# A bound on the row gathers of a graph layer: indices over N - 1 passed over silently

**Profiler page.** How to read it: one execution, slowest core, us unless ns; L and a number is a source line. 1 busy time by engine, 2 the same in 40 slices (tenths; PEclk the granted TensorE clock), 3 DMA queues, 4 the chain that set the end, 5 groups by cost and what they waited for, 6 DMA issues and landing times.

```text
span 998.5 us, 18276 instructions
## 1 busy us (share of the span) xinstructions
PE 842.3 (84%) x4904; PEld 563.9 (56%) x4904; DVE 529.3 (53%) x1321; ACT 298.0 (30%) x543; POOL 745.2 (75%) x791
## 2 busy tenths in 40 slices
PE   4674499999999999999999778877787887788886
PEld 3564366666666666666666545545555555555554
DVE  5883365555555555555565444544444444444453
ACT  4882232223322232223222222222222222222222
POOL 6777777777777777777777777777777777777773
PEclk9995599999999999999999999999999999999899
DMA  9529654454554555544555444444444444444431
GB/s 221 174 77 310 196 142 136 141 142 136 136 139 139 139 135 139 141 138 135 138 139 141 122 121 121 121 121 122 120 121 121 120 122 121 121 121 121 117 88 35
DMA packets 109880, 134.52 MB, mean 135 GB/s; under 512 B 50969, under 2 KB 68195, under 8 KB 109589
## 3 DMA queue, kind: packets, MB, share of 16 engines
q1 hardware_dynamic: 71754, 74.00, 25.7%
q0 software_dynamic: 25024, 51.30, 19.4%
q10 hardware_dynamic: 13000, 8.05, 2.8%
HBM read 120.63 MB, written 15.82 MB: 137 GB/s over the span
## 4 chain that ended last, share of the span: by engine, by line
POOL 30%; DMA 20%; issue 20%; PE 11%; DVE 8%; ACT 6%; ACTq 3%; SPq 1%; DVEq 0%; POOLq 0%
POOL G L332 19%; DMA out_dram<-res 14%; POOL x_sb L332 12%; PE bank L643 6%; ACT H L547 3%; DMA p_planes<-p_part 3%; ACTq L223 2%; PE bank L637 2%; DVE onehot L800 2%; DVE res L828 2%; DVE t_win L824 2%; PE bank L657 1%; DMA G<-q_table,idx_all 1%; ACT ST L553 1%; DMA x_sb<-q_table,idx_all 1%
## 5 line engine op out<-in xcount | busy, mean ns | idle before, releaser
L332 POOL DMA_INDIRECT G<-q_table,idx_all x452 | 430.5, 953 | 137.9 <-issue 133.0
L817 DVE TENSOR_TENSOR_SCAN S<-rowbuf,S,bank 128x512 f32<-128x512 bf16 x195 | 249.5, 1280 | 405.3 <-PE bank L643 398.6
L332 POOL DMA_INDIRECT x_sb<-q_table,idx_all x288 | 273.6, 950 | 87.8 <-issue 85.1
L547 ACT ACTIVATE H<-bank,b_col 128x512 f32<-128x512 f32 x196 | 134.7, 687 | 644.7 <-PE bank L637 307.0
L657 PEld LDWEIGHTS bank<-ST,L 128*42 128x42 f32 x1568 | 161.9, 118 | 154.1 <-ACT ST L553 142.1
L643 PE MATMUL bank<-H,w_sb 128*128 128x512 f32 x392 | 227.1, 662 | 23.1 <-ACT H L547 0.3
L657 PE MATMUL bank<-ST,L 128*42 128x129 f32 x1568 | 213.6, 278 | 0.7 <-ACT ST L553 0.7
L637 PE MATMUL bank<-ident,G 128*128 128x128 f32 x988 | 144.9, 290 | 45.4 <-DMA G<-q_table,idx_all 45.1
L637 PEld LDWEIGHTS bank<-ident,G 128*128 128x128 f32 x988 | 121.5, 193 | 72.7 <-DMA G<-q_table,idx_all 56.3
L649 PE MATMUL bank<-ident,S 128*128 128x128 f32 x784 | 121.0, 278 | 0.4 <-issue 0.4
L553 ACT ACTIVATE ST<-bank 128x512 f32<-128x512 f32 x196 | 115.6, 590 | 4.7 <-PE bank L649 4.6
(11 more groups left out here) (85 smaller groups left out, 283.1 us busy)
## 6 DMA issues: line engine op xcount, KB each, us to landing
rowbuf<-rows_dram SPq DMA_DIRECT2D x196, 256.0 KB
G<-q_table,idx_all POOLq DMA_INDIRECT x452
p_win<-p_planes SPq DMA_DIRECT2D x196, 31.5 KB
x_sb<-q_table,idx_all POOLq DMA_INDIRECT x288
x_win<-in_x_dram SPq DMA_DIRECT2D x196, 21.0 KB
out_dram<-res ACTq DMA_DIRECT2D x194, 21.0 KB
p_planes<-p_part SPq DMA_DIRECT2D x12, 336.0 KB
out_dram<-in_x_dram ACTq DMA_DIRECT2D x1, 3125.0 KB, 14.9
```

The lines of the kernel that those rows point to most:

```text
L332: pool.indirect_dma_start(edge_rows(g, t), None, q_table[:, :], idx_of(g * GT + t)).then_inc(signal, 16)
L547: act.activation(H[:, g % 2, :], A_ps[g % 2][:, :], ACT.Relu, bias=b1_col[:, :]).then_inc(S_["h_done"], 1)
L817: dve.tensor_tensor_scan(S[:, k, :], rowbuf[:, g % AHEAD, 1, :], M_ps[:, :], initial, ALU.add, ALU.max).then_inc(S_["scan_done"], 1)
```

**Timings so far.**

| | before |
|---|---|
| time, median of 3 (lowest to highest) | 998.62 us (998.3 to 1000.68) |
| the profiled execution: its own time, its span | 1000.44 us, 998.5 us |
| TensorE matmul, busy | 842.3 us (84%) |
| GpSimd, busy | 745.2 us (75%) |
| VectorE, busy | 529.3 us (53%) |
| ScalarE, busy | 298.0 us (30%) |
| DMA traffic, mean over the span | 135 GB/s |

**Computes.**

```python
row, col = (edge_index[0], edge_index[1])
x_col = x[col]
feat = jnp.concatenate([x_col, x[row] - x_col], axis=-1)
h = jax.nn.relu(feat @ W1 + b1)
messages = h @ W2 + b2
out = jax.ops.segment_max(messages, col, num_segments=x.shape[0])
out = jnp.where(jnp.isneginf(out), jnp.zeros_like(out), out)
...
h = jnp.maximum(_layernorm(x, axis=-1), 0.0)
x = x + _L0_gnn_ref(h, edge_index, L0_gnn_W1, L0_gnn_b1, L0_gnn_W2, L0_gnn_b2)
```

**Patch.** Every gather from the Q table is given a bound of N - 1 = 6249 and the setting by which an index over it is passed over with no error. Before, it had neither argument. All indices of this input lie between 0 and N - 1. The gathers of the first 11 groups, from x, are left as they were.

```diff
                 for t in tiles_in(g):
-                    pool.indirect_dma_start(edge_rows(g, t), None, q_table[:, :], idx_of(g * GT + t)).then_inc(signal, 16)
+                    pool.indirect_dma_start(edge_rows(g, t), None, q_table[:, :], idx_of(g * GT + t), bounds_check=N - 1, oob_is_err=False).then_inc(signal, 16)
```

**Forecast.** The prediction took GpSimd's 740 gathers, one after the other, to bound the kernel. It added 740 x 0.010 = 7.4 us for the bound to 998.6 us, giving 1006 us, range 994 to 1058 us.

**Outcome.** The edit cost 4.5% of the run time.

The changed kernel took 1044.16 us (median of 4 runs, 1043.63 to 1044.73), beside 999.34 us for the kernel before (4 runs). The ratio is 1.0451, with a 95% interval of 1.0439 to 1.0464: a loss of 44.8 us. The profiled execution has a span of 1041.8 us where it was 998.5.

The account below looks back on a forecast made before the run.

Parts of the forecast that it names:

- direction: Whole kernel: a small loss was called likeliest; slower by over 0.3% had a chance of 0.50.
- the gathers set the end: GpSimd's 740 gathers, 1.25 us each, take about 927 us of the 998.5 us span; TensorE waits for them.
- each nanosecond counts 740 times: GpSimd hardly waits for a free buffer, so 10 ns more on each gather are 7.4 us.
- the change adds only to the length of a gather, and moves no byte, wait or buffer: Each gather only gains a bound to compare with 128 indices; no row is passed over.
- the price of the bound, 10 ns a gather: Estimate for comparing the bound in each gather: 1% of its 950 ns, about 10 ns.
- The term of 7.4 us: Added time over all gathers on GpSimd: 740 x 0.010 = 7.4 us.
- dearer cases: A step for each row or an instruction more for each gather: 30 to 80 ns, giving 1021 to 1058 us.
- each gather's own cost is all that there is: The loss was counted only as the time added to one gather, 740 times; 7.4 us in the estimate.
- The way to the other side: Descriptor making is shorter in the silent form, saving some 15 ns a gather: 987 us; faster by over 0.3%: 0.13.
- the likeliest case of 1006: Whole kernel: a small loss, 998.6 us plus 7.4 us, giving 1006 us.
- upper end: Top of the predicted range, 1058 us, from the case of 80 ns more for each gather.

**Why the prediction was right in direction and wrong in size.**

The main cause: the bound makes each of the 740 gathers from the Q table 50 ns longer on GpSimd (median 997 ns, before 947; the gathers from x, which got no bound, take 945 in the same execution), and the gathers, one after the other with almost no wait for a buffer, set the end of the kernel. That is 740 x 0.050 = 37 us of the 44.8 us lost. The other 8 us are hold-ups of 0.1 us that the new length of a gather brought about: while TensorE still had gathered rows in stock, about every third gather ran into an operation of VectorE, 87 in all. Two VectorE operations can cause this here, the one-hot (the comparison that makes a group's selection matrix) and the last addition of a group. With both changed so that one operand stands in PSUM, the bounded kernel took 1035.58 us, 36.9 us over the kernel before (the two other forms were not tried without the bound; there the hold-ups of this kind come to 0.7 us in all).

- **That the gathers set the end, and that each nanosecond counts 740 times: right.** GpSimd's busy time in them grew by 43.5 us and the span by 43.3; the 0.30 us between two gathers and the landing of the last (3.18 us from its start, before 3.17) stayed as they were.
- **That the change adds only to the length of a gather, and moves no byte, wait or buffer: right in what counts.** It also adds 740 MOVEs of 29 ns to GpSimd's queue. They cost nothing: with the bound put into a register once, and the MOVEs gone, the kernel took 1045.27 us.
- **The step that failed: the price of the bound, 10 ns a gather.** That number, 1% of a gather, rested on no row; it measured 50 ns, 5%. The term of 7.4 us should have been 37. The bound alone, with the error on a larger index kept, made a gather 63 ns longer, and the kernel with the silent setting alone took 998.60 us, so the price is the bound's. The prediction also named dearer cases, a step for each row or an instruction more for each gather, at 30 to 80 ns, and the measured size is among these. The extra instruction is there and is not the cause. Whether the 50 ns are one fixed step or a small one for each of the 128 rows, about 0.4 ns each by that division, is open: no gather of another length was run.
- **That each gather's own cost is all that there is: wrong, by 8 us.** The prediction had no term for what a gather of another length does in step with VectorE. With 1.302 us from one gather to the next, three of them last 3.906 us, TensorE's work on a group 4.003 us, and the missing 0.10 us was made up by a hold-up in nearly every group, as long as TensorE still had rows in stock. With the two operations in other forms these hold-ups vanished and the time fell by 8.6 us.
- **The way to the other side, that the form with an error takes the longer way and the silent form saves 15 ns: wrong here.** Without a bound, silence alone took 998.60 us, as the kernel before, at 944 ns a gather; the kernel with neither had 947 and, in another execution, 944. Only beside a bound is there such a saving: the bound with the error kept took 1051.17 us at 1010 ns a gather, the bound with silence 1044.16 us at 997.

The measured 1044.16 us lies within the range of 994 to 1058 us, but 38 us over the likeliest case of 1006. That the range held it is in part luck: its upper end came from 80 ns a gather, and no case in it had the 8 us of hold-ups.

**What to carry to other kernels.**

Where a chain of equal small operations sets the end, their number is the factor on every price, and where no row shows the price, the dear case deserves as much weight as the hopeful one: here 740 gathers turned 50 ns into 37 us. Give an indirect gather a bound only when an index can really be out of range; if one is needed, the silent form was the cheaper. When two engines run at periods close to a small ratio (three gathers to one group), look in the timeline for an operation that is too long in each round, and change all the operations that can cause it at once: with the one-hot alone changed, the kernel still took 1043.57 us, because the hold-up went to the last addition.

**What the runs showed of the hardware that was not expected.**

- **A gather and VectorE can hold each other up, and fall into step.** Of the kernel after, the 87 gathers that were held up began 0.07 to 0.16 us after a one-hot of 0.33 us, and were 0.10 us too long on average. After the one-hot was given another form, 88 began 0.05 to 0.12 us after an addition of 0.28 us with two operands in SBUF, and were held up as much. It goes the other way too: in the kernel before, the 30 one-hots that began 0.50 to 0.60 us into a gather lasted 0.51 us on average in place of 0.33. With both operations changed the one-hot took 0.66 to 0.69 us wherever in a gather it began. The Trainium skill, in "SBUF — State Buffer", section "Who interferes with whom", says that VectorE and GpSimd share a pair of ports into SBUF, that a `tensor_scalar` in a 2-port mode can take the pair whole, and that an operation with two SBUF inputs takes its reading port, against a GpSimd instruction that reads SBUF. The traces fit both: the hold-ups of the first kind went when the one-hot became a `tensor_tensor` with one operand in PSUM, those of the second when t_win, an operand of the addition, stood in PSUM. That the one-hot ran in a 2-port mode, and that the ports are the reason, no trace here shows by itself.
- **How long the hold-up is depends on when the gather starts.** It was what was left of the VectorE operation 0.13 us after the start of the gather. In the kernel before, a gather that began with 0.25 us of the one-hot still to come was 0.13 us too long, and one with 0.17 us still to come 0.04 us. In the kernel after it is mostly 0.22 us and 0.10 us. The difference of the two is 0.13 us, within 0.01, in all 8 and all 87 hold-ups, and 0.12 us with the addition. This is why the hold-up can take the size that the rhythm needs. Gathers that began less than 0.06 us after the one-hot (6 in the kernel before, 4 in the kernel after) were not held up by it. All these counts are of gathers after the first 115 us.
- **The hold-up adjusts itself.** It was as long as three gathers fell short of TensorE's group: 0.10 us missing and 0.10 held up with gathers of 0.997 us; 0.06 missing and 0.06 held up with gathers of 1.010 us. In the kernel after 84 of the 87 lie between 140 and 484 us, while TensorE ran at its own 4.00 us a group on rows in stock.
- **The bound's price depends on what is done with an index over it, although none is:** 63 ns with the error, 50 ns without.
